# A distance-based attention on one core: scores from 64-row products of two heads side by side, in place of 128-row products of one head

## The diff under test

Scores are rewritten. The normalised tokens sum to zero over the features, so the last feature follows from the others: it is left out, and a row of ones takes its place (XZ, on both halves of the partitions). Queries and keys are not multiplied with each other: the query and key weights of each head are multiplied once into MM, and a "pair" product gives for every query what a raw key token has to be multiplied with, times -2, with the query's squared norm in the row that meets the ones. So a score product has 64 rows, and two heads lie side by side on the upper and lower rows. Values and key norms come from products by token, the norms by a square on ScalarE and a sum on VectorE. Units are now pairs of heads with four score banks; exponentials work in place; weighted sums stay products over 128 keys in pairs of column halves, one accumulator bank per batch parity. All products of the stage are fp32. Five small weight steps are put into the last batch of the first attention; GpSimd no longer scales and splits weights in the expert stage. Blank lines are left out of the cut.

```diff
+    for o in (0, D):
+        c[o:o + D - 1, C_DROP:C_DROP + D - 1] = np.eye(D - 1)
+        c[o + D - 1, C_DROP:C_DROP + D - 1] = -1.0
+    c[:, C_LAST + D - 1] = 1.0
...
+                def weights_turned():
+                    pe.wait_ge(sem("cd"), 1)
+                    for w in range(2):
+                        for p in range(H // 2):
+                            c = (w * (H // 2) + p) * 128
+                            last = nc.tensor.matmul(PS[:, TAIL + 1, c // 2:c // 2 + D], MQ[0:D, c:c + 128], CD[0:D, :],
+                                                    start=True, stop=True)
+                    last.then_inc(sem("w_mm"), 1)
+                def weights_dropped(k, bank, src):
+                    pe.wait_ge(sem("w_kept"), k)
+                    if k == 1:
+                        pe.wait_ge(sem("f_res"), upto(B - 2, 3, 3))
+                    for half in HALVES:
+                        last = nc.tensor.matmul(PS[half, bank, :], CD[half, :], src[half, :], start=True, stop=True)
+                    last.then_inc(sem("w_mm"), 1)
+                def weights_paired():
+                    pe.wait_ge(sem("w_kept"), 4)
+                    for p in range(H // 2):
+                        for half in HALVES:
+                            last = nc.tensor.matmul(PS[half, TAIL + 1, p * D:(p + 1) * D], WR_[half, 0, p, :], WR_[half, 1, p, :],
+                                                    start=True, stop=True)
+                    last.then_inc(sem("w_mm"), 1)
+                NORM = {1: (centred,), 5: (spreads,), 6: (weights_turned,),
+                        7: (router, lambda: weights_dropped(1, TAIL, MQ[:, H * D:2 * H * D])),
+                        8: (lambda: weights_dropped(2, TAIL + 1, WV),), 9: (lambda: weights_dropped(3, TAIL, MQ[:, 0:H * D]),),
+                        10: (scales, weights_paired)}
...
+                def weights_kept(k):
+                    act.wait_ge(sem("w_mm"), k + 1)
+                    if k == 4:
+                        last = nc.scalar.mul(MM[:, :], PS[:, TAIL + 1, 0:H // 2 * D], -2.0)
+                    else:
+                        dst = (WR_[:, :, :, :].rearrange("p w h d -> p (w h d)"), W2[:, 0, :, :].rearrange("p h d -> p (h d)"),
+                               W2[:, 1, :, :].rearrange("p h d -> p (h d)"), WQ[:, :])[k]
+                        last = nc.scalar.copy(dst, PS[:, TAIL + 1 - k % 2, :])
+                    last.then_inc(sem("w_kept"), 1)
...
-                        nc.gpsimd.memset(XK[:, :].bitcast(F32), 0.0).then_inc(sem("clear"), 1)
+                        nc.gpsimd.memset(XZ[:, :, :], 1.0).then_inc(sem("clear"), 1)
                         pool.wait_ge(sem("clear"), 3)
-                        nc.gpsimd.memset(KA[D:128, :, :, :], 0.25).then_inc(sem("clear"), 1)
-                        pool.wait_ge(sem("clear"), 4)
                     if p == 1:
-                        nc.gpsimd.tensor_scalar(MQ[:, :], MQ[:, :], VE[:, V_LS:V_LS + 1], None, ALU.mult).then_inc(sem("wqk"), 1)
-                        pool.wait_ge(sem("wqk"), 1)
-                        nc.gpsimd.tensor_copy(WH[:, 0:Y_VO], MQ[:, :]).then_inc(sem("wqk"), 1)
-                        pool.wait_ge(sem("wqk"), 2)
-                        nc.gpsimd.tensor_tensor(WL[:, 0:Y_VO], MQ[:, :], WH[:, 0:Y_VO], ALU.subtract).then_inc(sem("wqk"), 1)
-                        pool.wait_ge(sem("wqk"), 3)
+                        for k in range(2):
+                            nc.gpsimd.memset(XZ[k * D:k * D + D - 1, :, N:NK], 0.0).then_inc(sem("clear"), 1)
...
+        UNITS = 5
+        LAST = UNITS - 1
+        ACC, MADE = (0, 7), 5
+        PIECES = {0: ((None, "query0"), ("weigh", "pairs0")), 1: ((None, "query1"), ("weigh", "pairs1")),
+                  2: ((None, "keys"), ("weigh", None)), 3: ((None, "values"), ("weigh", None)), 4: ((None, "rest"), ("weigh", None))}
+        diagonal = [(r, c) for r in range(2) for c in range(2)]
...
+                def spread_out(b):
+                    i, o = divmod(b, 2)
+                    x = XM[HALVES[o], i, :]
+                    for k, half in enumerate(HALVES):
+                        nc.gpsimd.tensor_copy(XZ[k * D:k * D + D - 1, b, 0:N], x[0:D - 1, 0:N]).then_inc(sem("d_xa"), 1)
+                        pool.wait_ge(sem("d_xa"), 2 * b + k + 1)
+                    nc.gpsimd.tensor_copy(ZT[:, b, 32:64], XZ[:, b, 256:288]).then_inc(sem("d_x"), 1)
+                    pool.wait_ge(sem("d_x"), b + 1)
...
+                def query(n, s):
+                    if s == 0:
+                        need(pe, ("d_x", n + 1), ("d_vr", n), ("d_ls", n))
+                    else:
+                        need(pe, ("d_pr", 2 * n + 1))
+                    for r, c in diagonal:
+                        w = (4 * r + 2 * s + c) * D
+                        last = nc.tensor.matmul(PS[HALVES[c], MADE + r, 0:NP], WQ[HALVES[r], w:w + D], XZ[HALVES[r], n, 0:NP],
                                                 start=True, stop=True)
+                    last.then_inc(sem("d_q"), 1)
+                def pairs(n, s):
+                    need(pe, ("d_sq", 2 * n + s + 1))
+                    for r, c in diagonal:
+                        w = (2 * c + s) * D
+                        nc.tensor.matmul(PS[HALVES[c], MADE + r, 0:NP], MM[HALVES[r], w:w + D], XZ[HALVES[r], n, 0:NP],
+                                         start=True, stop=False, skip_group_check=True)
+                    for r, c in diagonal:
+                        last = nc.tensor.matmul(PS[HALVES[c], MADE + r, 0:NP], CO[HALVES[r], C_LAST:C_LAST + D], SQ[HALVES[r], s, c, :],
+                                                start=False, stop=True, skip_group_check=True)
+                    last.then_inc(sem("d_p"), 1)
+                def by_token(n, k):
+                    need(pe, ("d_ks", n + 1) if k else ("d_pr", 2 * n + 2))
+                    for r, c in diagonal:
+                        g = (2 * r + c) * D
+                        last = nc.tensor.matmul(PS[HALVES[c], MADE + r, :], XZ[HALVES[r], n, g:g + D],
+                                                W2[HALVES[r], k, :, :].rearrange("p h d -> p (h d)"), start=True, stop=True)
+                    last.then_inc(sem("d_v" if k else "d_k"), 1)
+                def rest(n):
+                    need(pe, ("d_vm", n + 1))
+                    for j in range(2):
+                        for c in range(2):
+                            last = nc.tensor.matmul(PS[HALVES[c], MADE, 0:4 * D].rearrange("p (k t d) -> p k t d", k=2, t=2),
+                                                    ZT[HALVES[c], n, 32 - 32 * j:96 - 32 * j], W2[HALVES[c], :, 2 * c + j:H:4, :],
+                                                    start=j == 0, stop=j == 1, skip_group_check=True)
+                    last.then_inc(sem("d_l"), 1)
+                def scores(b, m):
+                    if m == 0:
+                        need(pe, ("d_pr", 2 * b + 2))
+                    for t in range(2 if m < LAST else 1):
+                        need(pe, ("d_cl", clamps(b, m - 1) + 2 * t + 2 if m else 18 * b - (2 if t else 0)))
+                        if m < LAST:
+                            for r, c in diagonal:
+                                g = (2 * t + c) * D
+                                last = nc.tensor.matmul(PS[HALVES[c], 1 + 2 * t + r, 0:NP], XZ[HALVES[r], b, g:g + D],
+                                                        PR[HALVES[r], b % 2, m, :], start=True, stop=True)
                         else:
+                            for j in range(2):
+                                for r, c in diagonal:
+                                    last = nc.tensor.matmul(PS[HALVES[c], 1 + r, 0:NP], ZT[HALVES[r], b, 32 - 32 * j:96 - 32 * j],
+                                                            PR[HALVES[r], b % 2, 2 * c + j, :], start=j == 0, stop=j == 1,
+                                                            skip_group_check=True)
                         last.then_inc(sem("d_s"), 1)
+                def weigh(b, m):
+                    if m == 0:
+                        need(pe, ("d_vm", b + 1), ("d_res", b - 1))
+                    if m == LAST:
+                        need(pe, ("d_vr", b + 1))
+                    n = slot(b, m)
+                    for k in range(2 if m < LAST else 1):
+                        need(pe, ("d_e", 10 * b + 2 * m + (k + 1 if m < LAST else 2)))
+                        h = (m + 4 * k) * D
+                        for t in range(2):
+                            last = nc.tensor.matmul(PS[HALVES[t], ACC[b % 2], 0:NP],
+                                                    VM[:, b % 2, t, h:h + D] if m < LAST else VR[:, b % 2, t, :],
+                                                    EX[:, n, k, t, :], start=m == k == 0, stop=m == LAST)
                     last.then_inc(sem("d_pv"), 1)
...
+                def body(b):
+                    for m in range(UNITS):
+                        if m < LAST:
```

(223 more changed lines are left out.)

156 lines of the change are left out of this document (39 added, 117 removed).

## The computation

```python
def _L1_attn_ref(x, e, p, ln_scale, W_q, W_k, W_v, W_o, gamma):
    ...
    xn = _ln(x, ln_scale)
    Q = jnp.einsum('bse,hef->bhsf', xn, W_q)
    K = jnp.einsum('bse,hef->bhsf', xn, W_k)
    V = jnp.einsum('bse,hef->bhsf', xn, W_v)
    q2 = jnp.sum(Q * Q, axis=-1)[..., :, None]
    k2 = jnp.sum(K * K, axis=-1)[..., None, :]
    qk = jnp.einsum('bhsf,bhtf->bhst', Q, K)
    sqdist = jnp.maximum(q2 + k2 - 2.0 * qk, 0.0)
    scores = jnp.exp(-gamma * sqdist)
    out = jnp.einsum('bhst,bhtf->bhsf', scores, V)
    out = out.transpose(0, 2, 1, 3).reshape(B, S, H * E)
    return out @ W_o.T
...
h = h + _L1_attn_ref(_layernorm(h, axis=-1), ...)
```

## The kernel as it stood

| | |
|---|---|
| median of three runs | 698.52 us (698.47 to 699.04) |
| profiled execution | 698.84 us, span 697.0 us, mean granted TensorE clock 0.974 |
| TensorE matmul busy | 654.9 us (94%) |
| VectorE busy | 407.8 us (59%) |
| ScalarE busy | 373.5 us (54%) |
| GpSimd busy | 230.4 us (33%) |

### Its profile

How to read it: one execution, slowest core, us unless ns; L and a number is a source line. 1 busy time by engine, 2 the same in 40 slices (tenths; PEclk the granted TensorE clock), 3 DMA queues, 4 the chain that set the end, 5 groups by cost and what they waited for, 6 DMA issues and landing times. The chain is left out here.

```text
span 697.0 us, 16424 instructions
## 1 busy us (share of the span) xinstructions
PE 654.9 (94%) x6665; PEld 510.2 (73%) x6665; DVE 407.8 (59%) x832; ACT 373.5 (54%) x1032; POOL 230.4 (33%) x205
## 2 busy tenths in 40 slices
PE   9988999999999999999989999699999999999895
PEld 5777888898989898989847665476666666657555
DVE  2557475858575858575643333247777777754331
ACT  4666585747474656555246555135655454546431
POOL 4065444444453536354310451033232222201001
PEclk9999999999999999999999999859999999998999
DMA  8200000000000000000000000000000000000000
GB/s 288 98 1 2 2 1 2 2 2 2 1 2 1 2 2 1 2 3 1 1 2 2 3 2 2 0 1 2 1 1 1 0 1 1 1 1 1 1 17 17
DMA packets 5219, 8.31 MB, mean 12 GB/s; under 512 B 3608, under 2 KB 4120, under 8 KB 4760
## 3 DMA queue, kind: packets, MB, share of 16 engines
q1 hardware_dynamic: 4552, 7.20, 3.2%
q10 hardware_dynamic: 592, 0.07, 0.1%
HBM read 6.71 MB, written 0.55 MB: 10 GB/s over the span
## 5 line engine op out<-in xcount | busy, mean ns | idle before, releaser
L1334 POOL TENSOR_TENSOR STD<-STD,NN 91x492 f32<-91x492 f32 (+1 forms) x96 | 104.2, 1100 | 147.2 <-DVE NN L1487 80.8
L1487 DVE SCALAR_TENSOR_TENSOR NN<-ST,PS 91x492 f32<-91x492 f32 x96 | 62.8, 660 | 54.5 <-PE PS L942 54.2
L942 PE MATMUL PS<-ST 128*91 128x123 f32 x768 | 92.6, 271 | 1.9 <-DVE ST L1496 1.8
L942 PE MATMUL PS<-NN 128*91 128x123 f32 (+1 forms) x768 | 89.8, 267 | 2.1 <-DVE NN L1487 2.1
L942 PEld LDWEIGHTS PS<-ST 128*91 128x91 f32 x768 | 83.5, 159 | 7.3 <-DVE ST L1496 2.7
L942 PEld LDWEIGHTS PS<-NN 128*91 128x91 f32 x768 | 81.1, 159 | 10.2 <-DVE NN L1487 6.6
L2014 PE MATMUL PS<-QR,KA 128*128 128x270 f32 x256 | 72.3, 413 | 0.0
L1496 DVE SCALAR_TENSOR_TENSOR ST<-PS,STD 91x492 f32<-91x492 f32 (+1 forms) x96 | 56.5, 599 | 26.4 <-POOL STD L1334 18.5
L2130 DVE TENSOR_SCALAR CL<-PS,K 128x270 f32<-128x270 f32 x144 | 65.6, 495 | 10.2 <-PE PS L2014 4.5
L1213 ACT ACTIVATE STD<-ST 91x492 f32<-91x492 f32 (+1 forms) x96 | 51.0, 569 | 33.5 <-DVE ST L1496 33.5
L2071 ACT ACTIVATE EX<-CL,NG 128x540 f32<-128x540 f32 x64 | 46.7, 741 | 33.1 <-DVE CL L2130 33.1
(11 more groups left out here) (354 smaller groups left out, 1214.0 us busy)
## 6 DMA issues: line engine op xcount, KB each, us to landing
TP<-taps SPq DMA_DIRECT2D x1, 1204.0 KB, 15.0
MA<-mat SPq DMA_DIRECT2D x1, 1120.0 KB, 7.2
MF<-mat SPq DMA_DIRECT2D x1, 1024.0 KB, 11.8
WI<-wide SPq DMA_DIRECT2D x1, 902.0 KB, 8.7
CO<-const SPq DMA_DIRECT2D x1, 512.0 KB, 14.9
MQ<-mat SPq DMA_DIRECT2D x1, 512.0 KB, 15.4
out<-OS SPq DMA_DIRECT2D x8, 45.0 KB
XA<-xpatch SPq DMA_DIRECT2D x1, 256.0 KB, 3.1
```

The costliest lines, as they stand in the source:

```text
L942: last = nc.tensor.matmul(PS[0:NL, PINV + q, h % 4 * SW + c0:(h % 4 + 1) * SW], x[:, h, 0:NL], x[:, h, c0:SW], start=True, stop=True)
L1334: nc.gpsimd.tensor_tensor(TD[:, 4 * q:4 * q + 4, c0:SW], SA[:, 4 * q:4 * q + 4, c0:SW], NN[0:NL, 4 * q:4 * q + 4, c0:SW], ALU.subtract).th ...
L1487: v.scalar_tensor_tensor(out=NN[0:NL, own, :], in0=ST[0:NL, b % 2, own, :], scalar=N_S, in1=heads4(PS[0:NL, PINV + q, 0:4 * SW]), op0=ALU. ...
```

## On the chip

Change in run time: -4.2%.

The changed kernel takes 670.12 us (median of four runs, 668.11 to 672.56) against 698.78 us before on the same chip (median of four): 28.7 us less, ratio 0.958 with a 95% interval of 0.9527 to 0.9632. The profiled execution took 668.11 us with a span of 666.3 us. The four runs fall into two pairs, near 668.2 us at a mean clock of 0.978 and near 672.2 us at 0.971, which is why the median lies 2 us above the profiled one.

The account below looks back on a forecast made before the run. TensorE was taken to bound the second attention: a batch falls from about 20.0 to 15.6 us, 0.6 of it waits, 35 us less over eight; 2 us given back for weights. Forecast 665.5 us, range 653 to 681.

Parts of the forecast that it names:

- TensorE bounds the stage, before and after: Second attention: TensorE was the bound and stays it; VectorE would need 12.6 us a batch, ScalarE about 11.4.
- An old batch takes about 20.0 us: Second attention, old program: 138 TensorE instructions make one batch, about 20.0 us; eight take 160 us.
- The price of a quadrant is that of the expert stage, 61 ns, and 128 of them take 7.8 us: New batch: 16 query, 32 pair and 80 score quadrants at the expert stage's 61 ns each, 7.8 us.
- Products by token 1.9 us, weighted sums 4.5 to 5.1 us: New batch: 16 key and value products of 512 columns, 1.9 us; 36 weighted sums kept as column pairs, 4.5 to 5.1.
- The products for the last keys, 8 instructions, 0.5 us: New batch on TensorE: the remaining 8 instructions were put at 0.5 us.
- 0.6 us of waits a batch: New batch: two projection accumulator banks and four score banks tie the engines together, adding 0.6 us of waits.
- 35 us less over eight batches, start and end of the stage about equal: Second attention: at 15.6 us a batch, eight batches save 35 us; the stage's start and end stay about equal.
- 2 us for the weight products: First attention's last batch: turning weights needs about 4 us of TensorE and 3.5 of ScalarE; 2 us charged.
- The serial chain of score, clamp, exponential and weighted sum: Slower case, chance 0.04: chain serial in five units a batch, 4.3 us each, 21.5 us a batch, 712 us.

## Afterwards

### Why the prediction was nearly right, and which terms were off

The main cause of the 28.7 us by which the changed kernel is faster (698.78 to 670.12 us): with two heads side by side on 64 rows each, 16 quadrant instructions do in 1.14 us what 8 full-height ones did in 2.09 us. TensorE has no slack in this stage, so the time of one of its eight batches fell with it, from 20.38 to 15.84 us. Scores account for 3.58 us of TensorE's 4.52 us a batch. With full-height products put back into the changed kernel, a batch took 20.25 us and the kernel 704.73 us; with the two heads left in place but both read from the lower rows it took 19.10 us and 703.16 us. The Trainium skill, TensorEngine Tiling (Array Packing), section Overview, says of contractions of at most 64 rows: up to twice as fast. The measured step from 2.09 to 1.14 us is 1.83 times, so the trace agrees.

The prediction was 665.5 us with a range of 653 to 681 us; 670.12 us lies in it, 4.6 us above. Point by point:

- *TensorE bounds the stage, before and after.* Right. It was busy 99.09 of 101.86 us over five batches and is busy 79.11 of 79.11. VectorE and ScalarE were put at 12.6 and 11.4 us a batch; they are busy 11.2 and 9.7.
- *An old batch takes about 20.0 us.* It took 20.38, by six batches.
- *The price of a quadrant is that of the expert stage, 61 ns, and 128 of them take 7.8 us.* Right for long runs: 80 score instructions take 4.93 us, 62 ns each. The 16 query instructions, in runs of 8 beside weighted sums, take 1.17 us, 73 ns each. In all the 128 take 8.0 us.
- *Products by token 1.9 us, weighted sums 4.5 to 5.1 us.* Measured 1.99 and 4.85.
- *The products for the last keys, 8 instructions, 0.5 us.* Wrong by half: they take 0.97 us. In this kernel each half of the columns reads its own rows only, so the products use two of the four quadrants.
- *0.6 us of waits a batch.* Wrong: no TensorE wait is left in the steady stretch. The predicted 15.6 us and the measured 15.84 lie so near because this miss and the one before it nearly cancel, which is luck.
- *35 us less over eight batches, start and end of the stage about equal.* This term was mis-sized. Six batches gained 4.54 us each, 27.2 us, where 4.4 each were expected. The last one, which has no front part to run beside it, gained 2.4, and the stretch up to the first residual, much of it at half clock in either kernel, gained 2.8: 32.4 us instead of 35.
- *2 us for the weight products, of about 4 us on TensorE.* They took 5.5 us there. The expert stage began 2.9 us later, and 1.0 us of that came back by the start of the attention. Kernels with the same code ahead of the expert stage differ by 2.1 to 2.5 us at its start, so the size is rough.
- *The serial chain of score, clamp, exponential and weighted sum as the way to 712 us.* It did not come about: each unit's scores stand ahead of the unit before's weighted sums, and its clamps and exponentials run under those.

What the prediction did not see is that the parts depend on each other. Quadrant scores alone in the old program gave 1.5 us a batch (18.85 us), and with two heads' products standing together 2.3 us (18.07 us); the changed kernel with full-height scores gave 0.1 us (20.25 us); both together give 4.5 us. Two reasons are measured.

By start-to-start times, score products take longer beside products of the other height. In the old program 8 quadrants between full-height products take 0.69 us against 1.14 us for 16, and the old front part (the projections for the next batch) is all full-height. In the changed kernel, whose front is quadrants, full-height scores took 8.07 us a batch, against 7.55 in the old program, which ate most of the 0.57 us that its front part saved. That agrees with the Trainium skill, TensorEngine Tiling (Array Packing), section Tiling Modes: changing the tiling mode drains TensorE; no run here shows the drain by itself.

And with quadrant scores the old front's chain of projection, copy, square and next projection leaves TensorE idle 1.3 us a batch (0.55 before), 0.95 us once two heads' products stand together. With those together, taking the square out of the chain changed the batch by 0.15 us only, as the query copy's wait took its place. The changed kernel has no such idle time, so of the 2.2 us between 18.07 and 15.84 us about 0.95 is idle time; that the other 1.3 us or so is the cost of full-height front products beside quadrants was not tested by itself.

### What to carry to other kernels

Where TensorE has no slack and a contraction is 64 long, putting a second independent product on the other 64 rows nearly halves it (here 7.55 to 3.97 us a batch); price it from a stage of the same kernel that already runs quadrants. Let the products next to it have the same shape or stand in long runs, and remake the front part too, or much of the gain is lost: here quadrant scores alone gave 1.5 of 4.5 us a batch. Judge by a steady batch at full clock: of 15.2 us won in one stage, a later, unedited stage, at half clock in its last 13 us, took back 11.

### What the runs showed that was not expected

- Cutting only the scores of the old program into quadrants shortened the stage by 15.2 us, but the unedited last stage took 83.2 instead of 72.0 us at a granted clock of 0.50 over its last 13 us. With two heads' quadrants standing together, which moved the stage's end by 23 us (625.0 to 601.9 us), the kernel gained 20.1 us (698.26 to 678.16 us).
- Two products on the same rows are less than twice as slow: over a batch the 64 score instructions rose from 3.97 to 6.24 us, with 0.98 us more in the front part between them, 3.26 us more a batch in all.
- At the end of the first attention TensorE was busy 8.65 of 10 us at a granted clock of 0.87 before, and is busy 10.00 at 1.00 now that weight products fill it. The filling need not be the reason: in three kernels whose first attention is the old one (the old program with quadrant scores alone, with two heads' quadrants together, and with the later batches' squares left out besides) TensorE was about as busy in the same 10 us, at 1.00. In each line the number behind the comma is TensorE's busy time, the third from the end its clock:

```profile
340.00:350.00 10.00, 8.66 (x94) 7.88 (x96) 7.88 (x19) 1.35 (x4) 3.32 (x4) 1.00 0.00 0
340.00:350.00 10.00, 8.63 (x121) 7.35 (x119) 8.46 (x24) 1.64 (x4) 2.02 (x3) 1.00 0.01 2
340.00:350.00 10.00, 8.66 (x93) 7.87 (x95) 7.92 (x19) 1.32 (x4) 3.32 (x4) 1.00 0.00 0
```
